# GpSimd's additions and products moved out of VectorE's stretches, in a graph kernel on one Trainium2 core

## The chip, the cores and the metric

The kernel runs on one core of a Trainium2 chip. The metric is device time of one execution in microseconds (us). The engines of the core are named as in the profile: PE (TensorE, matrix products and transposes; PEld are its weight loads), DVE (VectorE), ACT (ScalarE), POOL (GpSimd) and SP (SyncE, which here only starts DMAs). PE, DVE and ACT reach the banks of PSUM, POOL does not.

## The reference

Three layers over one graph with N = 6250 nodes, E = 100000 edges and H = 128 features, all in float32:

```python
edge_index = jnp.stack([src, dst])
h = jnp.maximum(_layernorm(x, axis=-1), 0.0)
x = x + _L0_gnn_ref(h, edge_index, edge_weight, L0_gnn_W1, L0_gnn_b1, L0_gnn_W2, L0_gnn_b2)
h = jnp.maximum(_layernorm(x, axis=-1), 0.0)
x = x + _L1_gnn_ref(h, edge_index, L1_gnn_W1, L1_gnn_b1, L1_gnn_W2, L1_gnn_b2, L1_gnn_gamma, L1_gnn_beta)
```

`_L0_gnn_ref` is two rounds of a normalised graph convolution (a segment sum over the edges of gathered, weighted rows, a 128x128 product, relu) plus its input. `_L1_gnn_ref` gates each edge by a small network of both its ends and closes with a layer norm:

```python
agg = jax.ops.segment_sum(w[:, None] * x[src], tgt, num_segments=x.shape[0])
attended = x + agg
out = (attended - mu) * jax.lax.rsqrt(var + LN_EPS) * gamma + beta
```

## The kernel before

The 6250 nodes are 49 windows of 128 (`WINDOWS`), in 7 groups of 7 (`GROUP`, `GROUPS`). A window has its 128 nodes on the partitions and the 128 features along them. `X` [128, 49, 128] holds the residual stream, `Hn` and `T` are the two halves of `tables` (h, and a table to be gathered or the output), and `S` holds the sums over edges, transposed (features on the partitions). Each engine has its own program, written out by hand in order; semaphores connect them, and nothing reorders them.

**The start.** SP loads, DVE makes statistics of `X`, ACT writes h = relu(norm(x)) to `Hn` window by window and counts `s_h`. Once all 49 are there POOL adds `X += Hn` (L734). In the meantime DVE and PE find each node's sum of edge weights in `BATCHES` (14) of 64 steps: DVE builds one-hots (`matched`: L1520, L1522, L1526), PE crosses them (`crossed`: L885, 16 matmuls a batch, each recorded twice), DVE masks and reduces (`cut`: L1530, L1535), PE turns and places (L891, L896). The degrees give `dis`, the first table is scaled (L1561) and stored, and the gathers of the first layer begin.

**The layers.** In each of three layers POOL issues gathers (L763, 128 rows of a table in HBM each), DVE builds one-hots, PE multiplies rows with them and DVE adds the results into `S`.

**The middle.** Between the second and third layer PE multiplies `S` by W2 (L1108), DVE scales and adds the bias into `T` (L1967) and adds relu of it to `X` (L1976, inputs `T` and `X`), takes bn_stats (L1981), and per group runs `moments` (L1449 to L1455: mean and variance of 7 windows out of bn_stats' halves) and `scales` (L1461, L1462: 1/root and shift). ACT takes the root between the two (L1230), writes h (L1238, which counts `s_h`) and evacuates, PE turns h and multiplies it by both halves of AW (L1150, L1158), DVE adds a bias (L1971). SP stores each finished group (L659 to L661). POOL adds beta to `X` per group, as soon as ACT has read the group's 7 windows (L779). Then `X` holds x + h of the last layer's input plus beta. After all stores, SP lists the indices and POOL starts the gathers of the third layer, while DVE clears `S` and adds a shift to `localS` (L1938, both inputs in SBUF).

**The end.** After the third layer's sums PE transposes `S` back window by window (L1169). DVE adds `Hn` to it in place (L1994, "attended") and, one group later, takes bn_stats (L1997), moments and scales; ACT normalises into `T` (L1310, counts `s_normed`); POOL multiplies by gamma (L795) and adds `X` (L799), each 128x896, and SP stores the group (L680, L682). A step that needs an own earlier result on DVE goes through `link`: the instruction counts `s_dve` and DVE waits for that count.

## Time and profile before

| | us |
|---|---|
| median of 3 runs | 2460.91 |
| lowest, highest | 2447.14, 2495.09 |
| profiled execution | 2472.03 |
| its span, first to last instruction | 2470.2 |
| PE busy | 2024.3 (82%) |
| DVE busy | 1694.1 (69%) |
| POOL busy | 1553.1 (63%) |
| ACT busy | 870.8 (35%) |
| PE's mean granted clock | 0.905 of 2.4 GHz |

Busy shares are averages over stages with different limits: PE's 82% is mostly the three layers, in which the changed lines do not run. The degrees' batches run from 70 to about 195 us, the middle from 1490 to 1591, and the end from 2402 to 2470. Two levels of PE's clock occur, 0.50 (1.2 GHz) and 1.00 (2.4 GHz); a value between is a stretch that has both. Records of one engine overlap by up to 0.1 us, so in a row of instructions the distance of their starts is the price of one.

### The profile page before, as it was taken

How to read it: one execution, taken by the hardware profiler on the slowest of the kernel's cores; microseconds unless marked ns; L12 is line 12 of the kernel's file. 1: busy time of each engine (PE TensorE's matmuls, PEld its weight loads, DVE VectorE, ACT ScalarE, POOL GpSimd, SP SyncE). 2: the span in 40 equal slices, each digit the busy share in tenths (PEclk: the TensorE clock that was granted, in tenths of full speed). 3: DMA queues.
4: the chain of work that ended last, by engine and by line, in shares of the span. 5: the costliest groups of instructions: out<-in, count | busy, mean ns of one | idle time of the engine just before them, and what ended most of it. 6: DMA issues, size and time to landing. Idle time of an engine off the chain costs nothing.

```text
span 2470.2 us, 62253 instructions
## 1 busy us (share of the span) xinstructions
PE 2024.3 (82%) x16617; PEld 1779.5 (72%) x16617; DVE 1694.1 (69%) x5154; ACT 870.8 (35%) x2978; POOL 1553.1 (63%) x1420
## 2 busy tenths in 40 slices
PE   3794788888888896898899896589888989998881
PEld 2673577878787786788788785477777777787770
DVE  5877677777777766556555566676766776676667
ACT  0200132223222344333333333444444444444443
POOL 0205877777767713777777771377777777777654
PEclk8566898999898998999999997799999999999995
DMA  3002232222222213333333331565655566665541
GB/s 89 1 0 77 70 84 69 71 72 72 69 69 68 74 50 102 97 90 93 96 87 95 90 89 47 158 175 163 177 164 165 168 178 166 172 171 163 159 117 52
DMA packets 233607, 257.62 MB, mean 104 GB/s; under 512 B 65120, under 2 KB 200552, under 8 KB 233448
## 3 DMA queue, kind: packets, MB, share of 16 engines
q0 software_dynamic: 53312, 128.54, 18.8%
q1 hardware_dynamic: 180136, 127.44, 18.4%
q14 instruction: 118, 0.97, 0.1%
q8 instruction: 41, 0.67, 0.1%
HBM read 235.29 MB, written 19.84 MB: 103 GB/s over the span
## 4 chain that ended last, share of the span: by engine, by line
PE 41%; DVE 16%; issue 13%; POOL 12%; DMA 12%; DVEq 4%; ACT 1%; SPq 1%; POOLq 0%; ACTq 0%
POOL msg L763 12%; DMA msg<-rows,picked 10%; PE bank L975 6%; PE bank L955 4%; PE bank L1064 4%; PE bank L1008 4%; PE bank L1037 3%; PE bank L1042 3%; PE bank L964 3%; PE bank L1027 3%; PE bank L885 3%; DVE raw L1761 3%; DVE hot L1664 2%; PE bank L1067 2%; PE bank L1081 2%
## 5 line engine op out<-in xcount | busy, mean ns | idle before, releaser
L763 POOL DMA_INDIRECT msg<-rows,picked x1372 | 1483.4, 1081 | 604.7 <-issue 380.2
L1197 ACT ACTIVATE kept<-bank,weightS 128x128 f32<-128x128 f32 x1372 | 381.2, 374 | 817.4 <-PE bank L964 777.8
L975 PE MATMUL bank<-tables,kept 64*128 64x128 f32 x5488 | 379.1, 287 | 2.1 <-DVE S L1733 0.5
L964 PE MATMUL bank<-tables 128*128 128x128 f32 x2744 | 367.3, 284 | 9.3 <-issue 9.3
L955 PE MATMUL bank<-hot,msg 128*128 128x128 f32 x1568 | 263.6, 300 | 126.9 <-DVE S L1706 60.5
L975 PEld LDWEIGHTS bank<-tables,kept 64*128 64x128 f32 x5488 | 335.6, 193 | 30.7 <-ACT kept L1197 3.8
L964 PEld LDWEIGHTS bank<-tables 128*128 128x128 f32 x2744 | 327.1, 193 | 36.6 <-issue 9.9
L955 PEld LDWEIGHTS bank<-hot,msg 128*128 128x128 f32 x1568 | 216.1, 203 | 163.5 <-issue 126.9
L1719 DVE TENSOR_TENSOR tables<-iota,localS 128x768 f32<-128x768 f32 x224 | 218.3, 974 | 102.9 <-PE bank L975 101.4
L1713 DVE TENSOR_SCALAR tables<-lines,partIndex 128x768 f32<-128x768 bf16 x224 | 143.2, 639 | 146.8 <-DMA lines<-lists 114.5
L1037 PE MATMUL bank<-msg,ident 128*128 128x512 f32 (+1 forms) x336 | 162.9, 567 | 91.3 <-DMA msg<-rows,picked 91.2
L1664 DVE TENSOR_SCALAR hot<-iota,localM,wT 128x128 f32<-128x128 f32 x784 | 230.7, 363 | 0.3 <-DVEq L1652 0.3
L1861 DVE SCALAR_TENSOR_TENSOR bank<-bank,vec 128x128 f32<-128x128 f32 x588 | 154.1, 322 | 87.9 <-PE bank L1042 87.6
L1064 PE MATMUL bank<-tables,raw 128*128 128x256 f32 x686 | 207.8, 385 | 4.2 <-ACT kept L1297 4.2
L1276 ACT ACTIVATE gateM<-scoreM,ab 128x4 f32<-128x4 f32 (+1 forms) x168 | 49.9, 297 | 409.0 <-DVE bank L1861 405.1
L1280 ACT ACTIVATE hot<-hot,gateM 128x128 f32<-128x128 f32 x588 | 190.2, 391 | 5.4
L1027 PE MATMUL bank<-hot,msg 128*128 128x128 f32 x1176 | 159.3, 275 | 2.3 <-DVE S L1880 2.3
L1027 PEld LDWEIGHTS bank<-hot,msg 128*128 128x128 f32 x1176 | 144.8, 192 | 3.1 <-DVE S L1880 3.1
L1067 PEld LDWEIGHTS bank<-bwin,raw 128*128 128x128 f32 x686 | 131.5, 192 | 18.2
L1008 PE MATMUL bank<-raw,placeAt 128*64 128x98 f32 x784 | 95.9, 295 | 55.6 <-DVE raw L1761 55.6
L1008 PEld LDWEIGHTS bank<-raw,placeAt 128*64 128x64 f32 x784 | 89.5, 171 | 61.1 <-DVE raw L1761 61.1
L1067 PE MATMUL bank<-bwin,raw 128*128 128x128 f32 x686 | 132.5, 275 | 0.0
(275 smaller groups left out, 2783.0 us busy)
## 6 DMA issues: line engine op xcount, KB each, us to landing
lines<-lists SPq DMA_DIRECT2D x245, 192.0 KB
msg<-rows,picked POOLq DMA_INDIRECT x1372
bwin<-brows SPq DMA_DIRECT2D x224, 64.0 KB
rows<-tables SPq DMA_DIRECT2D x28, 448.0 KB, 3.4
kept<-places SPq DMA_DIRECT2D x84, 128.0 KB
wT<-lists SPq DMA_DIRECT2D x49, 192.0 KB
kept<-places SPq DMA_DIRECT2D x84, 96.0 KB
lines<-lists SPq DMA_DIRECT2D x35, 224.0 KB
```

What stands on the lines that cost most here:

```text
L763: pool.indirect_dma_start(out=msg[:, slot, 0:width], out_offset=None, in_=table[:, :], in_offset=bass.IndirectOffsetOnAxis(ap=picked[:, n, ...
L955: pe.matmul(bank[c % 2][:, 0:P], msg[:, j % SLOTS, 0:H], hot[:, j % SLOTS, :], start=(j == TILES_OF[c][0]), stop=(j == TILES_OF[c][-1])).t ...
L964: pe.matmul(got_bank(n, k), oneT(c % BUFS)[:, at:at + P], T[:, w, :], start=True, stop=True).then_inc(s_got, 1)
L975: last = pe.matmul(bank[4 + half][:, 0:P], kept[at, w % KEPT, :], hotP(c % BUFS)[at, k * P:(k + 1) * P], start=(w == 0), stop=(w == WINDOW ...
L1008: last = pe.matmul(bank[7][half * PLACE:(half + 1) * PLACE, 0:RECS * WINDOWS], placeOf[:, t, :], entry[:, t, :, :].rearrange("p r w -> p ( ...
L1027: pe.matmul(bank[p % 2][:, 0:P], msg[:, j % SLOTS, 0:H], hot[:, j % SLOTS, :], start=(j == tiles[0]), stop=(j == tiles[-1])).then_inc(lane ...
L1037: pe.matmul(bank[6 + p % 2][:, 0:n * P].rearrange("p (t f) -> p t f", f=P), ident[:, :], msg[:, first:first + n, H:2 * H], start=True, sto ...
L1064: pe.matmul(into[:, 2 * k * P:2 * (k + 1) * P].rearrange("p (a f) -> p a f", f=H), late(c % BUFS)[:, at:at + P], tables[:, :, w, :], start ...
L1067: last = pe.matmul(into[:, (2 * k + 1) * P:2 * (k + 1) * P], late(4 + c % BUFS)[:, at:at + P], bwin[:, 4 + c % BUFS, :], start=False, stop ...
L1197: act.activation(kept[:, w % KEPT, :], got_bank(n, k), ACT.Copy, scale=weightS[:, ds(i * WINDOWS + w, 1)]).then_inc(s_evac, 1)
L1664: dve.tensor_scalar(hot[:, slot, :], iota[:, :], local[:, at], wT[:, at], ALU.is_equal, ALU.mult).then_inc(lane.hot, 1)
L1719: dve.tensor_tensor(hotP(c % BUFS)[:, 0:size * P].rearrange("p (w f) -> p w f", f=P), iota[:, :].unsqueeze(1).to_broadcast([P, size, P]), ...
```

## The change

Four edits.

1. POOL's early sum `X += Hn` becomes 16 instructions: 15 of three windows (384 elements a partition) and one of four (512). The last counts `s_streamed`.
2. POOL's additions of beta wait for all 49 windows of the middle's h instead of group by group. They stay ahead of the third layer's gathers on POOL's queue.
3. At the end PE makes "attended" itself: for each window a matmul of `S`'s window with the identity and one of the identity with `Hn`, accumulated in one quarter of a bank (`attended(w)`; a group has two banks, four groups fit into the eight). From the fifth group on PE waits until ACT has normalised the group four earlier. DVE takes bn_stats straight from the bank, ACT reads the bank too, and DVE does the product with gamma and the sum with `X`, two groups behind.
4. `moments` runs its two additions before the subtraction, and has two links where it had three; the halving of the mean follows the first link.

```diff
@@ gpsimd, the start
             pool.wait_ge(s_h, WINDOWS)
-            pool.tensor_tensor(X[:, :, :], X[:, :, :], Hn[:, :, :], ALU.add).then_inc(s_streamed, 1)
+            for w in range(0, WINDOWS - 1, 3):
+                some = slice(w, w + 3 if w < WINDOWS - 4 else WINDOWS)
+                last = pool.tensor_tensor(X[:, some, :], X[:, some, :], Hn[:, some, :], ALU.add)
+            last.then_inc(s_streamed, 1)
@@ gpsimd, ahead of the third layer's gathers
+                    pool.wait_ge(s_h, 2 * WINDOWS)
                     for g in range(GROUPS):
-                        pool.wait_ge(s_h, WINDOWS + (g + 1) * GROUP)
                         pool.tensor_tensor(X[:, span(g), :], X[:, span(g), :],
                                            vec[:, 5, :].unsqueeze(1).to_broadcast([P, GROUP, H]),
                                            ALU.add).then_inc(s_streamed, 1)
@@ gpsimd, the end
-            pool.wait_ge(s_streamed, 1 + GROUPS)
-            for g in range(GROUPS):
-                pool.wait_ge(s_normed, (g + 1) * GROUP)
-                pool.tensor_tensor(T[:, span(g), :], T[:, span(g), :],
-                                   vec[:, 4, :].unsqueeze(1).to_broadcast([P, GROUP, H]),
-                                   ALU.mult).then_inc(s_scaled, 1)
-                pool.wait_ge(s_scaled, GROUPS + g + 1)
-                pool.tensor_tensor(T[:, span(g), :], T[:, span(g), :], X[:, span(g), :],
-                                   ALU.add).then_inc(s_final, 1)
@@ new helper
+        def attended(w):
+            g, k = w // GROUP, w % GROUP
+            return bank[g % 4 * 2 + k // 4][:, k % 4 * P:(k % 4 + 1) * P]
@@ tensor, the end
-                    for w in range(WINDOWS):
-                        if w >= GROUP:
-                            pe.wait_ge(s_attended, w - GROUP + 1)
-                        pe.transpose(bank[w % GROUP][:, 0:P], S[:, w * P:(w + 1) * P],
-                                     ident[:, :]).then_inc(s_back, 1)
+                    for g in range(GROUPS):
+                        if g >= 4:
+                            pe.wait_ge(s_normed, (g - 3) * GROUP)
+                        for w in of_group(g):
+                            pe.matmul(attended(w), S[:, w * P:(w + 1) * P], ident[:, :], start=True, stop=False)
+                            last = pe.matmul(attended(w), ident[:, :], Hn[:, w, :], start=False, stop=True)
+                        last.then_inc(s_back, 1)
@@ scalar, the end
-                    act.activation(T[:, w, :], Hn[:, w, :], ACT.Identity, bias=shift[:, w:w + 1],
+                    act.activation(T[:, w, :], attended(w), ACT.Identity, bias=shift[:, w:w + 1],
                                    scale=rstd[:, w:w + 1]).then_inc(s_normed, 1)
@@ vector, moments
                 half = stats[:, ws, 0]
+                dve.tensor_tensor(mean[:, ws], stats[:, ws, 1], stats[:, ws, 4], ALU.add)
+                dve.tensor_tensor(stats[:, ws, 2], stats[:, ws, 2], stats[:, ws, 5], ALU.add)
                 link(dve.tensor_tensor(half, stats[:, ws, 1], stats[:, ws, 4], ALU.subtract))
-                dve.tensor_tensor(mean[:, ws], stats[:, ws, 1], stats[:, ws, 4], ALU.add)
-
+                dve.tensor_scalar(mean[:, ws], mean[:, ws], 0.5, None, ALU.mult)
                 link(dve.scalar_tensor_tensor(half, half, 0.25, half, ALU.mult, ALU.mult))
-                dve.tensor_tensor(stats[:, ws, 2], stats[:, ws, 2], stats[:, ws, 5], ALU.add)
-                link(dve.tensor_scalar(mean[:, ws], mean[:, ws], 0.5, None, ALU.mult))
@@ vector, the end
-            for t in range(GROUPS + 1):
-                for k in range(GROUP):
-                    w, v = t * GROUP + k, (t - 1) * GROUP + k
-                    if t < GROUPS:
-                        dve.wait_ge(s_back, w + 1)
-                        dve.tensor_tensor(Hn[:, w, :], bank[k][:, 0:P], Hn[:, w, :],
-                                          ALU.add).then_inc(s_attended, 1)
-                    if 1 <= t <= GROUPS:
-                        last = dve.bn_stats(stats[:, v:v + 1, :], Hn[:, v:v + 1, :])
-                if 1 <= t <= GROUPS:
+            dve.wait_ge(s_streamed, 1 + GROUPS)
+            for t in range(GROUPS + 2):
+                if t < GROUPS:
+                    dve.wait_ge(s_back, t + 1)
+                    for w in of_group(t):
+                        last = dve.bn_stats(stats[:, w:w + 1, :], attended(w).unsqueeze(1))
                     link(last)
-                    moments(span(t - 1))
                 if 1 <= t <= GROUPS:
                     scales(span(t - 1), 2 + GROUPS + t)
                 if t < GROUPS:
-                    dve.wait_ge(s_attended, (t + 1) * GROUP)
+                    moments(span(t))
+                if t >= 2:
+                    here = span(t - 2)
+                    dve.wait_ge(s_normed, (t - 1) * GROUP)
+                    link(dve.tensor_tensor(T[:, here, :], T[:, here, :],
+                                           vec[:, 4, :].unsqueeze(1).to_broadcast([P, GROUP, H]), ALU.mult))
+                    dve.tensor_tensor(T[:, here, :], T[:, here, :], X[:, here, :], ALU.add).then_inc(s_final, 1)
```

How the instructions stand on the engines is shown at three places. The first is POOL's queue at the start (`tables` is `Hn` here), before:

```order
L734 TENSOR_TENSOR X<-X,tables 128x6272 [waits s_h]
L735 IOTA partIndex 128x1
L737 MEMSET onesB 128x128
L739 IOTA raw 128x1372 [waits s_prep]
L741 MEMSET raw 128x1372
L743 MEMSET raw 128x98 [waits s_const]
```

and now:

```order
L740 TENSOR_TENSOR X<-X,tables 128x384 [waits s_h]
L740 TENSOR_TENSOR X<-X,tables 128x384 x14
L740 TENSOR_TENSOR X<-X,tables 128x512
L742 IOTA partIndex 128x1
L744 MEMSET onesB 128x128
L746 IOTA raw 128x1372 [waits s_prep]
```

One instruction became sixteen; only the first of them waits.

The second is POOL's queue ahead of the third layer's gathers (`vec` holds beta), before, where each of the seven has a wait of its own:

```order
L779 TENSOR_TENSOR X<-X,vec 128x896 [waits s_h] x7
L768 UNCONDITIONAL_BRANCH [waits s_tables]
L768 ISA
L760 ISA [waits listed0]
L763 DMA msg<-rows,picked 128x256 [waits done]
L763 DMA msg<-rows,picked 128x256
```

and now, where only the first has one:

```order
L786 TENSOR_TENSOR X<-X,vec 128x896 [waits s_h]
L786 TENSOR_TENSOR X<-X,vec 128x896 x6
L775 UNCONDITIONAL_BRANCH [waits s_tables]
L775 ISA
L767 ISA [waits listed0]
L770 DMA msg<-rows,picked 128x256 [waits done]
L770 DMA msg<-rows,picked 128x256
```

The seven additions keep their place ahead of the gathers; what moved is when they can start.

The third is DVE's queue at the end, one group with the step to the next, before:

```order
L1997 BN_STATS stats<-tables 128x6
L1449 TENSOR_TENSOR stats<-stats 128x7 [waits s_dve]
L1450 TENSOR_TENSOR mean<-stats 128x7 [waits s_dve]
L1452 SCALAR_TENSOR_TENSOR stats<-stats 128x7
L1453 TENSOR_TENSOR stats<-stats 128x7 [waits s_dve]
L1454 TENSOR_SCALAR mean<-mean 128x7
L1455 SCALAR_TENSOR_TENSOR var<-stats 128x7 [waits s_dve]
L1461 RECIPROCAL rstd<-spread 128x7 [waits s_root]
L1462 SCALAR_TENSOR_TENSOR shift<-mean,rstd 128x7 [waits s_dve]
L1994 TENSOR_TENSOR tables<-bank,tables 128x128 [waits s_back,s_attended]
```

and now a whole round in the steady part (`tables` is `T`, `vec` holds gamma):

```order
L1991 BN_STATS stats<-bank 128x6 [waits s_back]
L1991 BN_STATS stats<-bank 128x6 x6
L1458 RECIPROCAL rstd<-spread 128x7 [waits s_root,s_dve]
L1459 SCALAR_TENSOR_TENSOR shift<-mean,rstd 128x7 [waits s_dve]
L1447 TENSOR_TENSOR mean<-stats 128x7
L1448 TENSOR_TENSOR stats<-stats 128x7
L1449 TENSOR_TENSOR stats<-stats 128x7
L1450 TENSOR_SCALAR mean<-mean 128x7 [waits s_dve]
L1451 SCALAR_TENSOR_TENSOR stats<-stats 128x7
L1452 SCALAR_TENSOR_TENSOR var<-stats 128x7 [waits s_dve]
L2000 TENSOR_TENSOR tables<-tables,vec 128x896 [waits s_normed]
L2002 TENSOR_TENSOR tables<-tables,X 128x896 [waits s_dve]
```

bn_stats reads the banks, the moments come behind the scales of the group before, and two large instructions close the round.

## Rows read from the trace of the kernel before

**Rows 1.** POOL in order of time: start us, duration us, line, operation [idle before]

```profile
77.41 13.44 POOL L734 TENSOR_TENSOR X<-X,tables 128x6272 f32<-128x6272 f32 x1 [72.72 <-ACT tables L1182]
90.80 0.14 POOL L735 IOTA partIndex<- 128x1 f32 x1
...
1580.63 2.08 POOL L779 TENSOR_TENSOR X<-X,vec 128x896 f32<-128x896 f32 x1 [7.00 <-ACT tables L1238]
1591.37 0.96 POOL L763 DMA_INDIRECT msg<-rows,picked  x1 [8.66 <-DMA picked<-srcT]
...
2461.96 2.07 POOL L799 TENSOR_TENSOR tables<-tables,X 128x896 f32<-128x896 f32 x1
```

**Rows 2.** DVE in order of time, 80 to 92 us

```profile
80.59 0.69 DVE L1530 TENSOR_TENSOR msg<-bank,sameStep 128x512 f32<-128x512 f32 x1 [3.72 <-PE bank L885]
...
82.30 9.10 DVE L1520 TENSOR_TENSOR msg<-iota,S 128x512 f32<-128x512 f32 x1
91.32 2.28 DVE L1522 TENSOR_TENSOR tables<-iota,S 128x2048 f32<-128x2048 f32 x1
```

**Rows 3.** Chain of waits, 73 to 105 us: start us, length us, what

```profile
73.51 7.05 PE bank L885 x32
...
94.26 7.04 PE bank L885 x32
```

**Rows 4.** Line L1976 alone: duration ns least/median/most

```profile
L1976 DVE SCALAR_TENSOR_TENSOR X<-tables,X x49: 275/281/2201, 1493.7 to 1567.4; 128x128 f32<-128x128 f32 x49
```

**Rows 5.** DVE's groups, 1500 to 1585 us: busy us, mean ns, idle us

```profile
L1976 DVE SCALAR_TENSOR_TENSOR X<-tables,X 128x128 f32<-128x128 f32 x39 | 19.8, 507 | 0.0
```

**Rows 6.** DVE's groups, 2403 to 2471 us

```profile
L1453 DVE TENSOR_TENSOR stats<-stats 128x7 f32<-128x7 f32 x7 | 10.5, 1501 | 0.2
```

**Rows 7.** All engines in order of time, near the end

```profile
2451.81 1.45 DVE L1997 BATCH_NORM_STATS2 stats<-tables 128x6 f32<-128x128 f32 x7
2451.93 2.80 ACT L1310 ACTIVATE tables<-tables,shift,rstd 128x128 f32<-128x128 f32 x7 [0.47 <-DVE shift L1462]
2453.29 0.17 DVE L1449 TENSOR_TENSOR stats<-stats 128x7 f32<-128x7 f32 x1
...
2454.07 0.17 DVE L1455 SCALAR_TENSOR_TENSOR var<-stats 128x7 f32<-128x7 f32 x1
```

**Rows 8.** All engines in order of time, the end's second group

```profile
2413.77 2.05 DVE L1450 TENSOR_TENSOR mean<-stats 128x7 f32<-128x7 f32 x1
...
2415.88 2.07 POOL L799 TENSOR_TENSOR tables<-tables,X 128x896 f32<-128x896 f32 x1
```

**Rows 9.** Chain of waits, 1490 to 1650 us

```profile
1559.95 2.05 DVE X L1976
...
1566.71 0.85 PE bank L1158 x4
...
1588.80 1.70 DMA picked<-srcT
```

**Rows 10.** DVE in order of time, from 198 us

```profile
198.49 7.10 DVE L1561 TENSOR_TENSOR tables<-tables,dis 128x896 f32<-128x896 f32 x7
```

**Rows 11.** Chain of waits, 2380 to 2471 us

```profile
2398.07 0.89 PE bank L1027 x8
...
2400.08 0.68 PE bank L1081 x6
```

**Rows 12.** Busy us (instructions) by stretch: PE, PEld, DVE, ACT, POOL; PE's clock, DMA share, GB/s

```profile
1600.00:1603.00 3.00, 3.00 (x12) 2.54 (x12) 2.40 (x5) 0.00 (x0) 2.35 (x3) 0.54 0.78 198
1603.00:1606.00 3.00, 3.00 (x21) 2.61 (x20) 3.00 (x16) 1.67 (x6) 2.13 (x3) 1.00 0.58 145
2401.50:2404.80 3.30, 0.98 (x7) 0.75 (x7) 0.45 (x2) 1.28 (x1) 0.00 (x0) 1.00 0.03 10
2404.80:2410.00 5.20, 4.33 (x14) 2.55 (x14) 5.00 (x27) 0.00 (x0) 0.00 (x0) 0.51 0.02 5
```

**Rows 13.** Line L1169 on PE: duration ns least/median/most

```profile
L1169 PE MATMUL bank<-ident,S x49: 272/475/478, 2403.8 to 2438.1; 128*128 128x128 f32 x49
```

More of the change, by code:

```diff
@@ L338, in gnn_kernel @@
         s_back = sem("s_back")
-        s_attended = sem("s_attended")
         s_normed = sem("s_normed")
```

## The prediction

> **What bounds the kernel now.** By the page PE is the busiest engine, but the change leaves its long stretches alone. It touches three short ones, so each is read from the chain of waits and from the order in time. What to look for there: a GpSimd (POOL) instruction that reads SBUF, and beside it a DVE instruction that takes far longer than its shape asks.
>
> Early, at 77.41, POOL's one sum of 6272 elements a partition takes 13.44 us [rows 1]. DVE's L1530 (one input in a bank) runs beside it in 0.69; L1520 (both inputs in SBUF) takes 9.10 and ends when POOL does [rows 1, 2]. The chain goes through that wait: PE's third batch starts at 94.26, although the first two (7.05 each, from 73.51) were through by 87.6 [rows 3].
>
> In the middle, where T and X are made for the third layer, L1976 (two SBUF inputs) has a median of 281 ns and a maximum of 2201 [rows 4]; 39 executions take 19.8 us [rows 5]. 39 x 0.281 is 11.0, so 8.8 us are stalls, under POOL's additions of beta of 2.08 each.
>
> At the end, L1453 takes 10.5 us for 7 tiny instructions [rows 6] whose like takes 0.17 [rows 7], and L1450 has stalls of 2.05 too [rows 8]. Seven groups take from PE's first transpose at 2403.8 [rows 13] to the end of L799 at 2464.03 [rows 1].
>
> **The change part by part. First, the sum in pieces.** Two rows of POOL's additions (6272 elements 13.44, 896 elements 2.08 [rows 1]) give a straight line, 0.17 us and 2.11 ns an element: an estimate of 0.98 us for 384 elements and of 16.0 for all 16 pieces. If DVE gets in between two pieces, each of L1520, L1522 and L1526 waits for one piece at most. From 82.37: 0.5 (half a piece) + 0.60 + 0.98 + 2.20 + 0.98 + 0.61 gives 88.3 (L1520 and L1526 have L1530's size; durations of [rows 2] less the 0.08 that records overlap), and PE starts its third batch there instead of at 94.26: 6.0 us won. With no wait at all PE itself (87.6) would bind: 6.7. The other bound is a train of pieces that never opens, 16.0 long instead of 13.44: 2.6 us lost. I take 6.0, since at the end DVE's L1450 is done at 2415.82 and POOL's next instruction starts at 2415.88 [rows 8]: DVE came in between the two. DVE's later instructions meet pieces too, up to about 103; PE's 7.04 a batch at this clock [rows 3] covers them, and each would cost 1 us without. POOL's own end moves by some 12 us, but nobody waits for it before L1561 at 198.49 [rows 10].
>
> The Trainium skill (SBUF — State Buffer, Who interferes with whom) says that the engine that issues first has the shared ports for its whole instruction and that the other one fully blocks. By that rule the lock is free at each piece's end and the sum stays as it is here; the 9.10 us agree with it.
>
> **Second, beta later.** The stalls of 8.8 us go, since POOL now waits for the last Relu. The moments have one wait for an own result less: an estimate of 0.09 us of their 0.95 (L1449's start to L1455's end [rows 7]), 0.6 in 7 groups. So the last Relu, after which POOL starts at 1580.63 [rows 1], comes at 1571.2 (the stalls stand in the chain, as 1559.95 [rows 9]). But now all seven additions follow that Relu, and behind them on POOL's queue stand the gathers of layer three: 7 x 2.03 (0.05 of each overlapped) is 14.2, then 0.9, as now from the landing of the indices (1588.80 + 1.70 = 1590.5 [rows 9]) to the first gather at 1591.37 [rows 1]. That puts the first gather at 1586.3, 5.1 us earlier: 4.3 of the 9.4 are eaten. DVE's L1938 (two SBUF inputs) and the memset behind it can be held by the same additions until 1585.4, still ahead of the first gather; SP's stores move with the Relus. Had the stalls been off the path altogether, the gathers would start at 1580.63 + 14.2 + 0.9 = 1595.7, 4.3 later; if shorter pauses also keep PE's clock up I allow 2 more, 7.1. I take 5.1, because the chain names the stalls.
>
> **Third, the end.** Gone are 49 DVE additions, 14 POOL instructions and every stall. New on PE: two accumulating f32 matmuls a window in place of one transpose, with two records each as other f32 matmuls here, so 196 records. New on DVE: 14 instructions of 896 elements, 1.01 each in a row (7.10 for 7 [rows 10]). A record costs 0.111 at 2.4 GHz (eight in 0.89 [rows 11]) and 0.213 at 1.2 GHz (four in 0.85 [rows 9]). PE has a pause from 2400.76 [rows 11] to 2403.8 which the change leaves; its clock is 1.00 until 2404.8 and 0.51 behind that [rows 12]. At the start of layer three it was back within some 4 us of steady work (0.54, then 1.00 [rows 12]), and PE will now run without a wait. So: 10 records by 2404.9, 18 at 0.213 until 2408.75 (group 0), then 3.1 a group: group 1 at 2411.9.
>
> DVE per group: seven bn_stats 1.45 and 0.05 to the link, scales 0.32, moments 0.78, product 1.01 + 0.1, sum 1.01: 4.7. Groups 0 and 1 meet no product: 2411.1, 2414.5. Five more rounds: 2438.1. ACT (2.80 a group [rows 7] and 0.3 for a root) and PE (3.1) stay below 4.7 and are hidden; if PE needed more than 4.7 it would set the pace. Behind that come ACT's root and the scales of group 6 (2438.8), its seven activations (2441.7), product and sum (2443.95), and 6.17 from the last sum to the end as now (2470.2 - 2464.03): 2450.1. Won: 20.1. Had the clock never fallen, group 0 would be there 1.85 earlier: 21.9. If it stayed low, 186 records x 0.213 from 2404.9 put group 6 at 2444.5, and 16.7 follow (its statistics 1.5, scales and moments 1.1, the product and sum of group 4 2.1, root and scales 0.7, ACT 2.9, product and sum 2.2, 6.2): 2461.2, won 9.0.
>
> **The sum.** 6.0 + 5.1 + 20.1 = 31.2 us off the profiled execution: 2472.0 becomes 2440.8. It lies 11.1 above the median of the three runs, 2460.9; the gain is the same in us, so I forecast 2460.9 - 31.2 = 2429.7.
>
> **Rivals.** *The train of pieces stays shut.* POOL's next instruction is recorded at 90.80, ahead of the sum's end at 90.85 [rows 1], so adjacent pieces may hand the ports to each other; in [rows 8] POOL waited for a semaphore between its two. Then early loses 2.6: gain 22.6, 2438.3. The Trainium skill (GPSIMD Engine Reference, Instruction dispatch) says that each of GpSimd's cores starts the next instruction as soon as its share of the last is finished, which speaks for this rival.
>
> *PE's clock stays at 1.2 GHz through the end:* gain 20.1, 2440.8. For it, the 0.51 behind 2404.8; against it, the rise to 1.00 elsewhere [rows 12].
>
> *The middle's stalls were hidden,* as DVE catches up while it waits for PE, and only the late gathers remain: gain 21.8, 2439.1. For it: at the low clock PE, with 0.85 for L1158 alone [rows 9], sets a window's pace. Against it: the chain.
>
> *Slower, by PE at the end:* the transposes there have a median duration of 475 ns [rows 13]. If each of the 196 records took that with no overlap, PE would end at 2496.9 and the span at 2513.6, 43.4 later; with the other 11.1 gained, 32.3 later: 2493.2. It decides from 0.31 us a record. Against it: four records in 0.85 for the same shape at the same clock [rows 9].
>
> **How the numbers follow.** Chances: forecast 0.52, shut train 0.2, low clock 0.13, hidden stalls 0.1, slower PE 0.03, two of the middle three together 0.02. The three runs lie up to 13.8 below and 34.2 above their median, so 2% (49 us) is about what a measurement of this kernel can tell from no change. Every case lies within it; the spread of runs leaves 0.05 for faster by more and 0.04 for slower by more, 0.91 within. Range: the best bounds 6.7 + 7.1 + 21.9 = 35.7 give 2425.2, less 13.8 is 2411; the worst of the cases that hold 9 in 10, 2440.8, and 13.8 again give 2454.
>
> **What would show it.** In the profile after: L1520 nowhere above 2 us and PE's third batch near 88; no stalled L1976; seven additions of beta back to back and the first gather 5 us earlier; 46 us from PE's first matmul of the end to the end of the span instead of 66, with DVE the busiest and a clock of 1.00 from about 2409 on. I would be wrong with an L1520 of still 9 us, gathers later than before, an end above 55 us, or a steady stretch whose time moves by more than all this.

## The result and the profile after

The changed kernel takes 2443.12 us (median of 20 runs, 2416.49 to 2458.71) where the kernel before takes 2478.94 (median of 20 runs beside them, 2447.14 to 2500.87). The ratio is 0.9862, 95% interval 0.9836 to 0.9888: faster by 1.4%, within 2%. Single runs of one kernel spread over some 50 us, and the ratios here and below leave out runs more than 1.5% above the fastest of their kernel, which cuts off part of that spread. The profiled execution has a span of 2439.5 us at a mean granted clock of 0.914, against 2470.2 at 0.905.

The forecast was 2429.7 (2411 to 2454) and 31.2 us won; the medians are 35.8 apart. The forecast is 13 us low. Its base alone was 18 us low, 2460.9 from three runs where twenty give 2478.9; that the gain came out 4.6 us larger took part of it back, so that the time lies within the range is partly luck.

**Early.** First the chain of waits of the changed kernel from 73 us (start, length, what), then GpSimd in order of time and the first DVE instructions beside its pieces.

```profile
73.60 7.05 PE bank L881 x32
...
99.23 7.04 PE bank L881 x32
```

```profile
77.50 21.13 POOL L740 TENSOR_TENSOR X<-X,tables 128x384 f32<-128x384 f32 x16 [72.80 <-ACT tables L1180]
...
84.65 3.04 POOL L740 TENSOR_TENSOR X<-X,tables 128x384 f32<-128x384 f32 x1
...
98.58 0.14 POOL L742 IOTA partIndex<- 128x1 f32 x1
```

```profile
82.37 1.47 DVE L1517 TENSOR_TENSOR msg<-iota,S 128x512 f32<-128x512 f32 x1
83.76 3.08 DVE L1519 TENSOR_TENSOR tables<-iota,S 128x2048 f32<-128x2048 f32 x1
86.76 1.48 DVE L1523 TENSOR_TENSOR msg<-msg,S 128x512 f32<-128x512 f32 x1
```

L1517 is the L1520 of before: 1.47 us instead of 9.10 [rows 2]. DVE gets in between two pieces, and then a piece has to wait for DVE: pieces start 0.96 us apart where DVE has no instruction of two SBUF inputs beside them, but the one from 84.65 takes 3.04, with L1519 beside it. Five of the 16 are held so, for 5.5 us together, and the train takes 21.13 us instead of 13.44 [rows 1]. Next, PE in order of time, and the stretches of 10 us (columns as in [rows 12]) of the changed kernel.

```profile
88.29 7.04 PE L881 MATMUL bank<-msg,tables 128*128 128x32 f32 x32 [0.57 <-DVE msg L1523]
...
109.27 7.04 PE L881 MATMUL bank<-msg,tables 128*128 128x32 f32 x32
```

```profile
110.00:120.00 10.00, 10.00 (x43) 8.22 (x42) 6.24 (x11) 0.00 (x0) 0.00 (x0) 0.50 0.00 0
```

The third batch starts at 88.29 instead of 94.26 [rows 3]. But PE, busy for all of these 10 us, has a granted clock of 0.50 (1.2 GHz) here, and it keeps it in 11 of the 14 batches; in the profile of before only 6 were at that level. A batch at 0.50 takes 10.04 us, one at 1.00 takes 6.93. So the next stage, DVE's first table (L1558 here, L1561 before), starts at 208.69 against 198.49 [rows 10]: 10.2 us later, in the stage that the change shortens.

**Middle.** DVE's line L1973 alone (least/median/most), then GpSimd in order of time.

```profile
L1973 DVE SCALAR_TENSOR_TENSOR X<-tables,X x49: 277/281/283, 1489.7 to 1551.0; 128x128 f32<-128x128 f32 x49
```

```profile
1563.71 14.54 POOL L786 TENSOR_TENSOR X<-X,vec 128x896 f32<-128x896 f32 x7 [86.56 <-ACT tables L1236]
1578.40 1.10 POOL L770 DMA_INDIRECT msg<-rows,picked  x1 [0.15 <-issue]
```

No instruction of L1973 is held any more (2201 ns at most in [rows 4]), and the additions lie in one row ahead of the gathers. Counted from L1973's first start, the last Relu releases GpSimd after 74.0 us instead of 87.0, and the first gather comes after 88.7 instead of 97.7.

**End.** DVE's groups from 2395 to the end; the stretches; and the last two DVE instructions.

```profile
L1991 DVE BATCH_NORM_STATS2 stats<-bank 128x6 f32<-128x128 f32 x49 | 10.4, 282 | 8.0 <-PE bank L1167 8.0
L2002 DVE TENSOR_TENSOR tables<-tables,X 128x896 f32<-128x896 f32 x7 | 7.6, 1092 | 0.2
L2000 DVE TENSOR_TENSOR tables<-tables,vec 128x896 f32<-128x896 f32 x7 | 7.6, 1086 | 0.5 <-ACT tables L1308 0.5
...
L1449 DVE TENSOR_TENSOR stats<-stats 128x7 f32<-128x7 f32 x7 | 1.2, 167 | 0.0
```

```profile
2395.20:2398.20 3.00, 3.00 (x14) 3.00 (x15) 0.00 (x0) 0.00 (x0) 0.00 (x0) 0.53 0.03 8
2398.20:2400.00 1.80, 1.80 (x19) 1.80 (x18) 0.00 (x0) 0.00 (x0) 0.00 (x0) 1.00 0.05 9
```

```profile
2432.87 1.09 DVE L2000 TENSOR_TENSOR tables<-tables,vec 128x896 f32<-128x896 f32 x1 [0.49 <-ACT tables L1308]
2434.00 1.09 DVE L2002 TENSOR_TENSOR tables<-tables,X 128x896 f32<-128x896 f32 x1
```

L1449 is the L1453 of before: 1.2 us for seven instead of 10.5 [rows 6]. After its third group DVE runs almost without a wait, in rounds of 4.69 us, and the end is 2439.5 - 2395.2 = 44.3 us long instead of 66.4.

### The profile page after: what moved, and what is told of

Same layout as the page of the kernel before. It is cut to its first block, busy times and chain, and to the rows that moved or that the text cites. A ratio compares the mean times of both kernels' runs of the same rounds, so it can differ in the third digit from the quotient of the medians.

```text
span 2439.5 us, 62513 instructions
## 1 busy us (share of the span) xinstructions
PE 2030.2 (83%) x16764; PEld 1796.8 (74%) x16764; DVE 1672.0 (69%) x5119; ACT 868.1 (36%) x2978; POOL 1519.5 (62%) x1421
## 4 chain that ended last, share of the span: by engine, by line
PE 41%; DVE 15%; issue 14%; DMA 13%; POOL 11%; DVEq 4%; SPq 1%; ACT 1%; POOLq 0%; ACTq 0%
DMA msg<-rows,picked 12%; POOL msg L770 11%; PE bank L971 6%; PE bank L951 4%; PE bank L1004 4%; PE bank L1060 3%; PE bank L960 3%; PE bank L1033 3%; PE bank L881 3%; PE bank L1038 3%; PE bank L1023 3%; DVE raw L1758 3%; DVE hot L1661 2%; PE bank L1063 2%; PE bank L1077 2%
## 5 line engine op out<-in xcount | busy, mean ns | idle before, releaser
L951 PE MATMUL bank<-hot,msg 128*128 128x128 f32 x1568 | 257.9, 297 | 123.7 <-DVE S L1703 60.8
L1858 DVE SCALAR_TENSOR_TENSOR bank<-bank,vec 128x128 f32<-128x128 f32 x588 | 154.0, 320 | 89.4 <-PE bank L1038 88.9
L1023 PE MATMUL bank<-hot,msg 128*128 128x128 f32 x1176 | 159.3, 275 | 3.4 <-DVE S L1877 3.4
```

The source lines that it names most:

```text
L951: pe.matmul(bank[c % 2][:, 0:P], msg[:, j % SLOTS, 0:H], hot[:, j % SLOTS, :], start=(j == TILES_OF[c][0]), stop=(j == TILES_OF[c][-1])).t ...
L1023: pe.matmul(bank[p % 2][:, 0:P], msg[:, j % SLOTS, 0:H], hot[:, j % SLOTS, :], start=(j == tiles[0]), stop=(j == tiles[-1])).then_inc(lane ...
```

## The experiments

Twelve runs, one of them of the changed kernel itself, each timed beside the kernel before. The last column gives the mean of all runs less the mean of all runs of before in the same comparison, with its standard error. e1 to e4 share their runs of before, and so do e5 to e8 and e9 to e11.

```
kernel                                runs  median   ratio [95%]              mean less before's
changed kernel (first measurement)     20  2443.12  0.9862 [0.9836, 0.9888]  -37.7 +- 4.3
e1 pieces only                         12  2481.23  0.9974 [0.9926, 1.0022]   -1.9 +- 5.3
e2 beta only                           12  2468.14  0.9981 [0.9938, 1.0023]   -7.8 +- 4.2
e3 end only                            12  2464.67  0.9991 [0.9952, 1.0031]  -12.5 +- 3.7
e4 changed kernel again                 6  2436.17  0.9853 [0.9796, 0.9911]  -38.6 +- 4.5
e5 GpSimd closes                        6  2455.42  0.9889 [0.9840, 0.9938]  -33.2 +- 5.7
e6 beta last                            7  2434.98  0.9792 [0.9745, 0.9839]  -48.9 +- 4.9
e7 spaced pieces                        6  2440.07  0.9834 [0.9783, 0.9885]  -43.8 +- 4.6
e8 13 matmuls more                      6  2443.27  0.9830 [0.9777, 0.9883]  -43.0 +- 4.8
e9 changed, one early sum              11  2450.68  0.9867 [0.9825, 0.9909]  -32.9 +- 4.6
e10 changed, old end                   12  2467.62  0.9942 [0.9903, 0.9982]  -12.2 +- 4.3
e11 40 matmuls more                    12  2484.85  1.0013 [0.9971, 1.0055]   +7.8 +- 4.7
e12 spaced pieces and beta last         6  2433.29  0.9817 [0.9753, 0.9881]  -41.5 +- 8.7
```

The stages of each one's profile, in us: start of the first table, batches at the low clock of 14, from the middle's first X to the first gather, layer three (first gather to PE's first matmul of the end), the end.

```
          table   low  middle  layer 3   end
before    198.5    6    97.7    812.4   66.4
changed   208.7   11    88.7    816.8   44.3
e1        207.2   11    97.6    819.0   66.7
e2        197.2    6    90.2    815.5   66.7
e3        215.6   12    96.8    822.1   44.8
e4        191.9    6    88.0    817.6   44.6
e5        183.6    3    88.0    816.5   51.7
e6        212.7   12    83.9    820.6   44.6
e7        198.0    8    87.8    817.4   45.8
e8        192.0    6    88.5    829.0   44.5
e9        208.0    9    88.9    823.4   44.5
e10       211.2   12    87.8    825.0   66.0
e11       187.2    3    88.9    858.7   42.9
e12       211.3   13    83.9    817.1   44.6
```

The middle and the end hardly vary between kernels that have the same code there (87.8 to 88.9 us for the middle as in the changed kernel; the new end 44.3 to 45.8, and 42.9 in e11). The first table varies by 32 us. Layers one and two, which the table leaves out, take 1281 to 1299 us, and layer three 812 to 829 (e11 aside); no run shows why.

**e1, the pieces alone.**

```diff
-            pool.tensor_tensor(X[:, :, :], X[:, :, :], Hn[:, :, :], ALU.add).then_inc(s_streamed, 1)
+            for w in range(0, WINDOWS - 1, 3):
+                some = slice(w, w + 3 if w < WINDOWS - 4 else WINDOWS)
+                last = pool.tensor_tensor(X[:, some, :], X[:, some, :], Hn[:, some, :], ALU.add)
+            last.then_inc(s_streamed, 1)
```

> The kernel before with the early sum in 16 pieces, and nothing else changed. Theory of the prediction: PE's third batch at about 88.3 instead of 94.26, and 6.0 us off the span. Rival (the clock eats it): the third batch comes at 88.3 as well, but PE's granted clock stays at 0.50 behind it, so that the batches go on taking 10 us each instead of 7, as in the profile of the changed kernel, where the first table is built 10.2 us later than before (208.69 instead of 198.49): the span 4 to 10 us longer. Second rival (that profile's clock was chance): the first table starts at 192 to 193, and the time is 6 us less.

Measured: 0.9974, which can't be told from no change. Third batch at 88.25, as forecast; but 11 batches at 0.50, and the first table 8.7 us later than in the profile of before. That is what the first rival said of the trace. Whether the pieces cause the low clock can't be told from this profile alone.

**e2, beta alone.**

```diff
+                    pool.wait_ge(s_h, 2 * WINDOWS)
                     for g in range(GROUPS):
-                        pool.wait_ge(s_h, WINDOWS + (g + 1) * GROUP)
```

> The kernel before with beta added behind the last Relu of layer two, and nothing else changed. Theory of the prediction: from the first middle instruction of DVE (1493.14 before) to POOL's first addition 8.8 us less than the 87.5 of before, and the first gather 4.5 us earlier; the span 4.5 less. Rival (the stalls cost more than their own length, since PE's matmuls wait in pairs and its clock falls in the gaps): 11 to 13 us less to the additions, the first gather 8 to 9 earlier, the span 8 to 9 less. Second rival (the middle's gain in the changed kernel was chance): no difference that can be measured.

To the first addition 75.5 instead of 87.0 (11.5 less), the first gather 7.5 earlier: the rival, but for the last half us. DVE's groups in this stretch, before and then in e2, show where it comes from:

```profile
L1976 DVE SCALAR_TENSOR_TENSOR X<-tables,X 128x128 f32<-128x128 f32 x49 | 22.6, 461 | 0.0
...
L1971 DVE TENSOR_TENSOR tables<-bank,vec 128x128 f32<-128x128 f32 x46 | 13.2, 288 | 16.6 <-PE bank L1158 16.5
```

```profile
L1976 DVE SCALAR_TENSOR_TENSOR X<-tables,X 128x128 f32<-128x128 f32 x49 | 13.7, 281 | 0.0
L1971 DVE TENSOR_TENSOR tables<-bank,vec 128x128 f32<-128x128 f32 x46 | 13.2, 287 | 14.5 <-PE bank L1158 14.5
```

The stalls are 22.6 - 13.7 = 8.9 us, as forecast. Beside them DVE's waits for PE shrink by 2.1: a stalled DVE held up PE, which then was late for DVE. PE's own waits for DVE and ACT fall by 7.5 (28.9 to 21.4), and its matmuls take 56.5 us instead of 59.8, as its clock over the stretch rises from 0.73 to 0.76. No run tells apart what of the 2.6 us beyond the stalls is the waits and what the clock.

**e3, the end alone.** All parts of the diff that concern the end, with the moments as before:

```diff
-                        pe.transpose(bank[w % GROUP][:, 0:P], S[:, w * P:(w + 1) * P],
+                            pe.matmul(attended(w), S[:, w * P:(w + 1) * P], ident[:, :], start=True, stop=False)
+                            last = pe.matmul(attended(w), ident[:, :], Hn[:, w, :], start=False, stop=True)
```

> The kernel before with the new end on PE, DVE and ACT alone, and nothing else changed. Theory of the prediction: 46 us (44 in the profile of the changed kernel) from PE's first matmul of the end to the end of the span instead of 66, and 20 to 22 us off the span. Rival (the long layers hold the difference between the two profiles, since they moved by 14.2 and 4.2 us in it): the end gives 22 in the trace, but the time falls by more than 25 or less than 15.

The trace has the end at 44.8, as forecast, yet the time falls by 12.5 +- 3.7 only. In its profile, the first table starts at 215.6 (12 batches at the low clock) and layer three takes 9.7 more than in the profile of before. So the time follows the rival; the trace does not, and e10 measures the same part again.

**e4, the changed kernel again.**

> The changed kernel once more, for a second profile of it. If the low clock of the early batches belongs to the change, the first table is built at 205 to 210 again; if it was chance, at about 192, and the span is about 2429 to 2433. The time against the kernel before: 31 us less by the sum of the prediction, 34 by the first measurement.

The same code has its first table at 191.92 now, with 6 batches at the low clock, and a span of 2430.0. Its stretches:

```profile
110.00:120.00 10.00, 10.00 (x71) 8.22 (x71) 8.99 (x12) 0.00 (x0) 0.00 (x0) 0.82 0.00 0
```

PE is busy for 10.00 us in both profiles; here it gets 0.82, in the first 0.50. So the low clock does not belong to the change. Over all profiles it fell on 3 to 13 batches with the early sum in pieces and on 6 to 12 without. What decides it is not known. Between two executions of one program the first table moves by 16.8 us, three times what the pieces win.

**e5, GpSimd closes.** Product and last sum go back to GpSimd; DVE keeps its statistics on the banks.

```diff
-                if t >= 2:
-                    here = span(t - 2)
-                    dve.wait_ge(s_normed, (t - 1) * GROUP)
-                    link(dve.tensor_tensor(T[:, here, :], T[:, here, :],
...
+            pool.wait_ge(s_streamed, 1 + GROUPS)
+            for g in range(GROUPS):
+                pool.wait_ge(s_normed, (g + 1) * GROUP)
```

> The changed kernel with the end's product and last sum given back to GpSimd (14 instructions of about 2.08 us each, 4.2 a group), the rest of the end on PE, DVE and ACT as changed. DVE's own work falls to 2.7 us a group. Theory A (the end was slow because the engines block each other): the 29 us of GpSimd lie over DVE's scales and moments, instructions of 0.17 us take up to 2 us again, and the end is 52 to 58 us long instead of 44.5, 8 to 13 us more in all. Theory B (the end was slow by the 49 additions and by DVE's share of it): the end is 42 to 47 us long and the time does not change.

The end takes 51.7 us, 7.2 more than in e4 (51.73 less 44.55) and 7.4 more than in the changed kernel's first profile: between A's 52 to 58 and B's 42 to 47, nearer to A. DVE's groups in its end, then GpSimd:

```profile
L1461 DVE TENSOR_SCALAR mean<-mean 128x7 f32<-128x7 f32 x7 | 10.0, 1432 | 0.2
L1470 DVE SCALAR_TENSOR_TENSOR shift<-mean,rstd 128x7 f32<-128x7 f32 x7 | 6.0, 857 | 0.2
```

```profile
2395.66 2.09 POOL L802 TENSOR_TENSOR tables<-tables,vec 128x896 f32<-128x896 f32 x1 [0.47 <-ACT tables L1319]
2397.83 2.13 POOL L806 TENSOR_TENSOR tables<-tables,X 128x896 f32<-128x896 f32 x1
```

Instructions of 0.17 us take up to 2 again. Where the 7.4 us lie is read from the last shift and the last sum, in e5 and then in the changed kernel's first profile (whose last sum is shown above):

```profile
2415.16 1.67 DVE L1470 SCALAR_TENSOR_TENSOR shift<-mean,rstd 128x7 f32<-128x7 f32 x1
...
2421.65 2.07 POOL L806 TENSOR_TENSOR tables<-tables,X 128x896 f32<-128x896 f32 x1
```

```profile
2430.09 0.17 DVE L1459 SCALAR_TENSOR_TENSOR shift<-mean,rstd 128x7 f32<-128x7 f32 x1
```

Counted from PE's first matmul of the end (2378.17 and 2395.19), the last shift is done 3.6 us later in e5, although DVE has 2.2 us less of its own to do in a round: that is DVE blocked. From there to the end of the last sum it is 6.9 us instead of 4.8, since GpSimd's product and sum take 4.2 and DVE's 2.2. From the last sum to the end of the span it is 6.2 instead of 4.4. So both theories hold in part: half of the 7 us is blocking, the rest GpSimd's own time and a longer way out. The other 15 of the end's 22 us belong to the rest of the edit, the 49 additions that went to PE above all; its parts weren't tried apart. L1461 has one input in SBUF and is blocked as well; L1469, a reciprocal with one input in SBUF, runs beside GpSimd's product in 0.20. The Trainium skill (SBUF — State Buffer, Who interferes with whom) says that tensor_scalar can enter modes that take the shared ports; the trace agrees (1432 ns in the mean for L1461, 172 for the same line in the changed kernel).

**e6, beta last.** The additions stand behind layer three's gathers on GpSimd's queue.

```diff
-                    pool.wait_ge(s_h, 2 * WINDOWS)
-                    for g in range(GROUPS):
-                        pool.tensor_tensor(X[:, span(g), :], X[:, span(g), :],
...
+            pool.wait_ge(s_h, 2 * WINDOWS)
+            for g in range(GROUPS):
+                pool.tensor_tensor(X[:, span(g), :], X[:, span(g), :],
```

> The changed kernel with the additions of beta put behind the third layer's gathers on GpSimd's queue. Theory of the prediction (the additions of 14.5 us hold back the gathers of layer three): the first gather comes 84 to 85 us after the middle's start instead of 88.0 to 88.7, and the time falls by 3.9. The additions then run from about 2383 to 2398 of the changed kernel's span, beside DVE's last work of layer three. Rival (they block DVE there, on the path): the gathers come earlier, but the end starts later by as much or by up to 10 us. Second rival: nothing, since the third layer makes up for a start that is 4 us earlier.

The first gather comes after 83.9 us instead of 88.0 to 88.7 (4.1 to 4.8 earlier), the end keeps its 44.6, layer three (820.6) lies within what the others show. The additions run from 2397.36 to 2411.65, beside DVE's last work of the layer and the first 3 us of the end; DVE's instructions there read a bank and keep their 0.3 us. By the differences to before, e6 is 10 to 11 us faster than the changed kernel, with an error of 6 to 7. The 3.9 of the theory fits; the second rival isn't excluded, as layer three moves by more than 4 us between profiles.

**e7, spaced pieces.**

```diff
-            for w in range(0, WINDOWS - 1, 3):
-                some = slice(w, w + 3 if w < WINDOWS - 4 else WINDOWS)
+            CUTS = 12
+            for n in range(CUTS):
+                pool.wait_ge(s_crossed, n + 1)
+                some = slice(4 * n, 4 * n + 4 if n < CUTS - 1 else WINDOWS)
```

> The changed kernel with the early sum in 12 pieces of 4 windows (1.8 us each), each piece started when a batch of PE is done, so that it falls beside DVE's instructions that read a bank. Theory of the prediction: L1519, now 3.08 twice or so with pieces beside it, takes 2.28 everywhere, the third batch starts by 87.8 and the fourth by 98 instead of 99.2; at most 1.5 us of the span. Rival (PE's clock decides the stage): the fourth batch as early as that, but the first table anywhere between 190 and 216, as in the six profiles so far, by when the granted clock rises from 0.50 (at 104, 104, 109, 150, 157 and 173 so far).

Third batch at 87.79, fourth at 97.67 instead of 99.23; the first table at 197.95 with 8 batches at the low clock. Both theories hold: the fourth batch comes 1.6 us earlier, and the clock hides it. How much of that reaches the first table isn't shown, and the times (43.8 less than before, where the changed kernel has 38) can't tell.

**e8 and e11, PE kept busy.** Matmuls of zeros fill PE's pause ahead of the batches; 13 of them in e8, 40 in e11.

```diff
+            for _ in range(40):
+                pe.matmul(bank[4][0:STRIP, 0:PLACES], zeros[:, 0:STRIP], columns[:, :], start=False, stop=False,
+                          skip_group_check=True)
```

> The changed kernel with 13 matmuls of a zero matrix (26 records of 0.44 us, 11.4 us) added on PE at 60.6, in the 13 us in which it waits for DVE's first batch; they add zeros to the degrees' bank. Theory (what PE does ahead of the batches decides when its granted clock rises): with no pause ahead of them the clock is at 1.00 by about 85 to 90, the batches take 6.94 us instead of 10.04 from there on, and the first table starts at 180 to 187 against 191.9 and 208.7 in the two profiles of the changed kernel; the time falls by 8 to 20 us, and it spreads less. Rival (the rise is not tied to the pause): the rise comes between 104 and 173 as before, and the time does not change.

> The changed kernel with 40 matmuls of a zero matrix on PE at 60.6 instead of 13, so that they last until DVE's first batch is there (20 records at 0.235 us until about 65.3, then 60 at 0.125: to 72.8); with 13 they ended at 67.5 and the clock was back at 0.50 when the batches began at 73.7. Theory (the clock falls in a pause of some us and a batch begun at the high clock keeps it): 1.00 from 73.7 on, the first two batches in 8 us instead of 13.9, then 6.94 a batch, which is DVE's pace; the first table starts at 178 to 184. Rival (the batches' own small matmuls, 32 columns each, do not hold the clock): it falls again within the first batches and rises between 101 and 173 as before; the first table at 185 to 213, and no change in time. If the clock stayed low from 60.6 on, the matmuls would end at 79 and all would be 5.7 later.

PE in order of time, first e8, then e11:

```profile
60.58 6.89 PE L899 MATMUL bank<-columns,zeros 128*32 128x200 f32 x26
73.73 13.86 PE L881 MATMUL bank<-msg,tables 128*128 128x32 f32 x64 [6.26 <-DVE msg L1526]
```

```profile
60.22 15.55 PE L899 MATMUL bank<-columns,zeros 128*32 128x200 f32 x80
75.70 9.03 PE L881 MATMUL bank<-msg,tables 128*128 128x32 f32 x64
87.09 7.04 PE L881 MATMUL bank<-msg,tables 128*128 128x32 f32 x32 [2.10 <-DVE msg L1526]
```

In e8 the added matmuls took 6.89 us where 11.4 were expected, so a pause of 6.26 was left. The clock rose during them (0.86 in the us from 65) and was at 0.50 when the batches began; the theory wasn't tested, and the time did not change. e11 tests it. Its stretches, while PE works on the first two batches:

```profile
78.00:80.00 2.00, 2.00 (x21) 2.00 (x20) 0.51 (x1) 0.00 (x0) 2.00 (x3) 1.00 0.00 0
80.00:82.00 2.00, 2.00 (x17) 2.00 (x16) 1.97 (x3) 0.00 (x0) 2.00 (x3) 0.76 0.00 0
82.00:84.00 2.00, 2.00 (x11) 2.00 (x11) 2.00 (x2) 0.00 (x0) 2.00 (x3) 0.50 0.00 0
```

The clock is 1.00 when the batches begin and falls to 0.50 within the second of them, with PE busy throughout and ahead of the wait of 2.10. That is the rival: the batches did not hold it. The first two took 9.03 us instead of 13.86, but they started 2 us later, behind the added matmuls, and the third gained 1.2 (87.09 for 88.29). The first table came at 187.2, within what the others show without it. Yet e11's time is 46 us longer than the changed kernel's. PE's waits in layer three of e11 (us in total, times, longest), and one place of it:

```profile
PE bank L1036 <- DMA msg<-rows,picked: 101.6, 53, 20.5
PE bank L1036 <- issue: 32.0, 6, 7.6
```

```profile
1812.32 1.16 PE L1026 MATMUL bank<-hot,msg 128*128 128x128 f32 x8 [0.98 <-DVE S L1880]
1820.77 2.05 PE L1036 MATMUL bank<-msg,ident 128*128 128x512 f32 x2 [7.29 <-issue]
```

Such a wait, in which the profile shows nothing that PE waits for, comes five times for 5.2 to 7.6 us, some 123 us apart, always at L1036, so once in a turn of the loop. No such wait over 1 us stands in layer three of any other profile, but for one of 2.05 in e3. The profiles' lists of DMA queues, e11 and then the changed kernel:

```profile
q8 instruction: 87, 1.43, 0.2%
```

```profile
q8 instruction: 42, 0.69, 0.1%
```

87 packets of instructions instead of 42 (41 or 42 in all others): 0.74 MB more, for a program only 54 records of filler longer than e8. When they come shows where: this is the same queue from 1850 to 2250 us of e11.

```profile
q8 instruction: 29, 0.48, 0.5%
```

In all 13 other profiles that queue moves nothing in these 400 us. So the loop of layer three now fetches instructions in every turn. The Trainium skill (Runtime: NRT & Kernel Launch, Instruction fetch mechanics) says that a taken branch to a place outside of what is loaded forces a fetch before the engine can go on; the packets and the period agree. 32 of the 41 us by which layer three is longer than in e4 are these waits; what the rest of it is stays open.

**e9 and e10, one part undone.** The changed kernel with one early sum (first diff), and with the old end (second).

```diff
-            for w in range(0, WINDOWS - 1, 3):
+            pool.tensor_tensor(X[:, :, :], X[:, :, :], Hn[:, :, :], ALU.add).then_inc(s_streamed, 1)
```

```diff
-                            last = pe.matmul(attended(w), ident[:, :], Hn[:, w, :], start=False, stop=True)
+                        pe.transpose(bank[w % GROUP][:, 0:P], S[:, w * P:(w + 1) * P],
```

> The changed kernel with the early sum in one instruction again, and nothing else undone. Theory of the prediction, corrected by the profiles (the fourth batch comes 5.3 us earlier with the pieces, and what follows takes the rest from the clock): 5 to 6 us slower than the changed kernel, 2446 on the chip where that one has 2440. Rival (which batch finds the clock at 1.00 decides, and the pieces do nothing that can be measured): within 3 us of it.

> The changed kernel with the old end, and nothing else undone. By the stages of the profiles (66.6 us for the old end, 44.5 for the new one): 22 us slower than the changed kernel, and 11 to 20 faster than the one before. Rival, by the time of the kernel that had the new end alone (12.6 us less than before by the means of its runs): 13 slower than the changed kernel only. In the trace the end takes 66 to 67 us in either case.

e9 is 4.8 to 5.8 slower than the changed kernel by the differences to before, with an error of 6: it fits the theory and doesn't exclude the rival. e10 is 25 to 26 slower: the end is worth its 22 us here, where e3 showed 12.5.

**e12, both edits that the profiles speak for**, e6's and e7's together (their two diffs in one kernel).

```diff
+                pool.wait_ge(s_crossed, n + 1)
...
+            pool.wait_ge(s_h, 2 * WINDOWS)
```

> The changed kernel with both edits that the profiles speak for: the early sum in 12 pieces that each wait for a batch of PE, and the additions of beta behind the third layer's gathers. By the stages: the fourth batch at 97.7, the first gather of layer three 84 us after the middle's start, the end 44.6 us; 4.3 and 1.5 us less than the changed kernel, so 42 to 44 less than before, 2436 to 2438 where before has 2480. Rival (the code is placed otherwise and PE's loop of layer three waits for its instructions, as in the kernel with 40 more matmuls): the pieces of the trace as said, but layer three over 830 us long with waits that the profile gives to issue, and over 80 packets instead of 41 in the second instruction queue; the time 10 to 40 us longer than that.

Fourth batch at 97.17, first gather after 83.9, end 44.6, 42 packets, no wait for issue: all as expected, and not the rival. 13 of 14 batches fell on the low clock in the profile. 2433.29 is the lowest median of all and 41.5 +- 8.7 less than before; that it beats the changed kernel is seen in the stages (6 us) and not shown by the times.

**The sum of the parts.** The three parts, each of one size, put by weighted least squares through the seven comparisons that hold them (changed kernel twice, e1, e2, e3, e9, e10), come out at 4.7 +- 3.2 (pieces), 11.7 +- 3.0 (beta, the moments' part with it) and 18.7 +- 2.7 (end): 35 us together, by the stages 5 + 9 + 22 = 36. With the shared runs of before taken into account they are 5.6, 12.6 and 18.9, each +- 2 to 3. The largest misfits are e3's 6.2 and e10's 4.1 us, no more than such errors give, so nothing requires that the parts act on each other.

## Why the prediction was right, and where it was off

**Early, forecast 6.0.** That DVE gets in between two pieces is right: 88.29 against a forecast of 88.3, and the rival of the shut train fell. But the term is what reaches the next stage, and that is less. In e3 and in the changed kernel's first profile, where the fourth batch is at the same low clock, the fifth starts at 114.56 and 109.27: 5.3. L1517, L1519 and L1523 of the fourth batch meet pieces too and add 0.82 ahead of PE, which the text took as covered. Over all profiles the first table starts at 3.1 us for every batch at the low clock plus 173.1 to 175.5 with the pieces (seven profiles: changed, e1, e4, e5, e6, e8, e10) and plus 178.4 to 180.1 without (before, e2, e3, e9): 5.2 between the means. The pieces alone were put at 16.0 us, and with DVE's instructions between them the stretch was to last until about 103; it took 21.13 and ended at 98.6. (The line through the prediction's two rows starts at 0.19 us, not 0.17; that moves its 88.3 by 0.05.)

**Middle, forecast 5.1.** The stalls (8.8) were read rightly, measured 8.9 in e2, and the later gathers eat 4.0 where 4.3 were forecast. What was missing is the echo: PE and DVE wait for each other in this stretch, so a stall of one comes back as a wait of the other, 2.6 us more in e2, with the clock's share in it. In the kernels that have the moments' part too, the release of GpSimd comes after 73.1 to 74.2 us instead of e2's 75.5, so 1.3 to 2.4 more where 0.6 were forecast, and the first gather is 9.0 earlier than before; that part wasn't tried alone. The bound of 7.1 was too low. The Trainium skill (SBUF — State Buffer, Who interferes with whom) says that whoever issues first has the shared ports for its whole instruction; the trace agrees, with stalls of up to 2201 ns under additions of 2.08 us [rows 4, 1] and none (283 ns at most) once the additions come later.

**End, forecast 20.1.** It took 22.1 off. DVE's round was forecast at 4.7 and took 4.69. From PE's first matmul to the end of the last sum the working gives 2443.95 - 2403.8 = 40.15 us, the trace 2435.09 - 2395.19 = 39.90. The clock was forecast high for 1.1 us and low for the rest of group 0, until 4.95; it was low from the first matmul and back at 1.00 after 3, and group 0 was there after 4.85, so this misreading cost nothing. DVE still waits for PE ahead of groups 1 and 2 (0.72 and 0.47 us) and sets the pace from there on. From the last sum to the end of the span it is 4.41 us, not 6.17 as with GpSimd's last sum: that is 1.76 of the 2.0 us by which the term was short. e5, where GpSimd makes the last sum again, has 6.2.

**The sum.** 31.2 forecast; the two profiles are 30.7 apart in span, but only because 10.2 more in the early stage, 14.2 less over layers one and two and 4.4 more over layer three nearly cancel. Of these only about 5 us, hidden in the first, are the change's: the pieces take 5 off the early stage, and five more batches at the low clock put 15.5 on it. The 35.8 of the medians is the fairer figure; the stages make it 36, 5 more than forecast: 4 in the middle, 2 at the end, and 1 less early. **The step that missed** most is the base, 2460.9 for 2478.9, and with it the range's low part: three runs that lay 48 us apart gave no median to 10 us. Among the terms of the gain it is the middle, 5.1 for 9.0, beyond its own bound. The base's 18 us and the gain's 5 pull the time opposite ways, so the forecast is nearer to the measured time than its base was.

## What to carry over

Read a gain in the stage where it arises and compare stages between several profiles: here the early stage of two executions of one program differs by 17 us, more than the pieces and the later beta (5 and 9) are worth together. Where engines of a loop wait for each other, count a stall with its echo. After any edit look at the packets of the instruction queues and at waits for "issue": 40 added matmuls in a place where PE would have waited made a loop elsewhere 41 us longer, where 13 of them had left it without such waits.

## What was not expected of the hardware

- In 14 profiles the first full batch of PE that ran faster than at 0.50 began at 99 us at the earliest and at 187 at the latest (e11's, with filler ahead of it, aside), with PE busy without a pause from the fourth batch on; between 3 and 13 of 14 batches ran at the low level, 3.1 us each. In e8 and e11 the granted clock rose during the added matmuls (0.86 in the us from 65, 1.00 from 64 to 66), and in e11 it fell again within the second batch, with PE busy.
- A loop's instructions can be fetched again in every turn (87 packets instead of 42, 29 of them in 400 us in which no other profile has one), with PE idle for 5 to 8 us a turn.
- Over a train of short GpSimd instructions DVE and GpSimd get in between each other: a piece of 1.00 us takes 1.44 or 3.04 with a DVE instruction of two SBUF inputs beside it.
- DVE's tensor_scalar on 7 elements with one input in SBUF is held by GpSimd as one with two inputs is: 1432 ns in the mean in e5 instead of 172.
